# Queries and keys projected in mid step, other work spread one item behind each head, x loaded early

## The chip, the cores and the metric

One core of a Trainium2 chip. The time is that of the device for one execution, in microseconds. The kernel before took 964.03 us, the median of three runs (961.75 to 965.27).

## The reference

```python
x = x + attention(layernorm(x))     # 32 batches x 256 tokens x 128, 16 heads of depth 8
x = x + mixture(layernorm(x))

q, k, v = heads(xn @ wq), heads(xn @ wk), heads(xn @ wv)
weights = softmax(q @ k.T / sqrt(8))
attention = concat(weights @ v) @ wo + bo

probs = softmax(flat @ router_w.T)              # 8 experts, the two best of each token
out = sum over e: square(relu(flat @ w_fc[e].T)) @ w_proj[e].T * combine[:, e:e+1]
out = out + square(relu(flat @ shared_fc.T)) @ shared_proj.T       # 8192 tokens, d_ff 512
```

## The kernel before

The program has one hand-written stream of instructions for each engine, with semaphores between them. Its first part is attention with the routing, its second the mixture of experts (8 tiles of 512 tokens with the shared weights, 39 routed tiles, 8 shared ones), its third adds up the parts and stores.

Attention is a pipeline over batches. Step t, from -3 to 33, handles different batches in different stages; each step has 16 slots h, one for each head:

- batch t + 3: VectorE takes the statistics of x (`stats_in`, two BN_STATS, and `mean_variance`, two BN_AGGR); GpSimd normalises x (`normalise_in`) and adds the bias bo to it.
- batch t + 2: TensorE turns the normalised x (`xnT_use`) and projects queries and keys into one bank (`project_qk`). Both are needed to nearly full precision, so they are split into three bf16 parts each: ScalarE copies the first (`q_hi`), VectorE subtracts (`qk_left`), ScalarE copies the second (`qk_mid`), GpSimd subtracts for the third (`qk_lo`). SP stores the parts to DRAM.
- batch t + 1: SP loads them back as stacks of 48 rows, six pairs of parts by depth 8 (`q_stack`, `k_stack`); TensorE projects v.
- batch t: for each head TensorE multiplies the scores (L643, twice) and VectorE takes the row maximum (`row_max`, L1050). The scores go round three PSUM banks (`S_BANK`).
- batch t - 1: the maxima are split in bf16 parts too (`split_max`, four small operations), turned (`maxT`) and put as three further rows under the stacks.
- batch t - 2: the same product turned (L666), which with those rows gives scores less maximum; ScalarE takes the exp (L877); TensorE multiplies by v with a column of ones (`pv`, L677).
- batch t - 3: the heads are turned (`oT`), divided (`reciprocals`, `normalise`), turned (`concT_use`), projected (`project_o`), and added to x plus bo (`residual`); statistics of the result (`stats_out`).
- batch t - 4 and older: `normalise_out` on GpSimd, `xn2T_use`, router logits, and in groups of four batches the 30 links of the routing chain on VectorE, set by `LINK_SLOT` to slots of steps with t % 4 = 0, 1 and the first of 2, and the scatter of rows on GpSimd (t - 10).

The turned x, v, maxima, second normalised x, concatenated heads and the product with wo share the bank ps_shared in turn (`SHARED_USES` counts the turns). Queries and keys share ps_turn with `oT`.

The slots are written out in each engine's `step(t)`. A step of TensorE before, with slot numbers: x turned before 0, v before 3, `oT` behind 4, maxima before 5, the second x before 7, heads before 8, wo before 10, router behind 10, q and k before 12; the pv products behind 1, 2, 5, 6, 9, 10, 13, 14. ScalarE copies q and k before the exp of slot 12 and the second part behind that of slot 14; VectorE subtracts before the maximum of slot 13. A batch of x is loaded alone, 128 KB, into a ring of 8 (`x_in`).

Ahead of step -3 SP loads x of batches 0 and 1, the weights, bo; then filler rows, the shared weights and a fill of the last slot rows. TensorE and GpSimd wait for all weights and bo.

## Time and profile before

| | |
|---|---|
| median of three runs | 964.03 us |
| profiled execution | 964.48 us |
| its span, first to last instruction | 962.8 us |
| busy: TensorE, its weight loads | 882.2, 571.1 us |
| busy: VectorE, ScalarE, GpSimd | 740.9, 579.8, 510.1 us |
| mean granted clock of TensorE | 0.946 of 2.4 GHz |
| first scores | 27.22 us |
| last row maximum ends | 531.94 us |

Busy is the union of the time that an engine's instructions take; idle time before an instruction is shown in brackets with what ended it. A granted clock of 1.00 is 2.4 GHz, 0.50 is 1.2.

### The profile page before, as it was taken

Reading aid. Unit: us, or ns where it says so; the run is one execution under the profiler, and the core shown is the slowest. Engines: PE = TensorE matmul, PEld = TensorE weight load, DVE = VectorE, ACT = ScalarE, POOL = GpSimd, SP = SyncE. Lnnn points to the kernel's source line nnn. Section 1 sums busy time; section 2 is a strip of 40 time slices with the busy share of each in tenths; the row PEclk is TensorE's granted clock in tenths of the full one; section 3 lists DMA queues with packets and bytes.
Section 4 is the critical chain, followed back from the end, with each engine's and each line's share of the span. In section 5 each row is a group of like instructions: output and inputs, shape, how many; then the busy total and the mean of one; then the engine's idle time right before and its main releaser. Section 6 shows DMA issues by size and latency. Waiting matters only on the chain.

```text
span 962.8 us, 22324 instructions
## 1 busy us (share of the span) xinstructions
PE 882.2 (92%) x7696; PEld 571.1 (59%) x7696; DVE 740.9 (77%) x1786; ACT 579.8 (60%) x1164; POOL 510.1 (53%) x657
## 2 busy tenths in 40 slices
PE   2789999999898999999989988999999999999995
PEld 1334444444443444444434347799999999999985
DVE  2779989899998898989998437777777777777673
ACT  2157877687776777867777643345555454545541
POOL 5132433466665665656653426505555555555497
PEclk9569999899999999999999769899999999999998
DMA  5646354545454545453542002525555554554286
GB/s 124 140 91 146 98 121 106 125 117 137 120 133 118 136 121 133 116 138 101 147 109 63 26 12 75 172 66 166 156 156 169 146 173 147 166 150 143 65 276 218
DMA packets 108692, 123.28 MB, mean 128 GB/s; under 512 B 13798, under 2 KB 81510, under 8 KB 108582
## 3 DMA queue, kind: packets, MB, share of 16 engines
q1 hardware_dynamic: 99494, 102.70, 40.6%
q0 software_dynamic: 9088, 19.15, 6.4%
q8 instruction: 64, 1.05, 0.5%
q14 instruction: 46, 0.38, 0.1%
HBM read 69.91 MB, written 51.00 MB: 126 GB/s over the span
## 4 chain that ended last, share of the span: by engine, by line
PE 70%; DVE 12%; issue 5%; POOL 5%; ACT 4%; DMA 2%; SPq 1%; POOLq 0%; DVEq 0%
PE ps_o L677 13%; PE ps_s L643 11%; PE ps_s L801 10%; DVE neg_max L1050 6%; PE ps_st L817 6%; PE ps_o L817 5%; PE ps_turn L817 5%; PE ps_st L801 3%; PE ps_turn L689 2%; PE ps_shared L632 2%; POOL row_place L598 2%; PE ps_shared L712 2%; DVE qk_place L1045 2%; PE ps_shared L783 2%; PE ps_o L723 2%
## 5 line engine op out<-in xcount | busy, mean ns | idle before, releaser
L1050 DVE TENSOR_REDUCE neg_max<-ps_s 128x2 f32<-128x512 f32 x512 | 342.1, 684 | 62.6 <-PE ps_s L643 57.3
L877 ACT ACTIVATE prob_place<-ps_st 128x512 f32<-128x512 f32 x512 | 293.4, 600 | 68.7 <-PE ps_st L666 64.8
L643 PE MATMUL ps_s<-k_place,place 48*128 48x256 bf16 x1024 | 192.0, 286 | 36.7 <-DVE neg_max L1050 20.4
L589 POOL DMA_INDIRECT pair_rows<-x_place,mark_row x156 | 149.7, 960 | 140.9 <-DVE mark_row L1237 76.9
L666 PE MATMUL ps_st<-place,k_place 51*128 51x256 bf16 x1024 | 190.6, 283 | 2.4 <-ACT prob_place L877 2.4
L677 PE MATMUL ps_o<-prob_place,v_aug 128*32 128x256 f32 x2048 | 174.0, 414 | 0.7 <-ACT prob_place L877 0.7
L945 ACT ACTIVATE k_place<-prob_place 128x512 f32<-128x512 f32 x148 | 93.2, 631 | 124.4 <-DVE prob_place L1220 116.1
L643 PEld LDWEIGHTS ps_s<-k_place,place 48*128 48x128 bf16 x1024 | 63.9, 96 | 154.0 <-DVE neg_max L1050 96.0
L544 POOL DMA_INDIRECT slot_rows<-row_place,choice_row x128 | 126.0, 984 | 38.6 <-issue 31.8
L1220 DVE TENSOR_SCALAR prob_place<-ps_s 128x512 f32<-128x512 f32 x165 | 113.5, 691 | 10.2 <-PE ps_s L801 5.4
L527 POOL TENSOR_TENSOR rstd<-mv,eps_sb 128x2 f32<-128x2 f32 x64 | 12.7, 198 | 199.3 <-DVE mv L1038 196.1
L801 PE MATMUL ps_s<-xT_parts,fc_parts 128*128 128x512 f32 x351 | 90.2, 401 | 0.0
L945 ACT ACTIVATE prob_place<-prob_place 128x512 f32<-128x512 f32 x72 | 45.4, 631 | 58.5 <-DVE prob_place L1220 54.1
L677 PEld LDWEIGHTS ps_o<-prob_place,v_aug 128*32 128x32 f32 x2048 | 41.5, 111 | 59.1 <-issue 37.0
L666 PEld LDWEIGHTS ps_st<-place,k_place 51*128 51x128 bf16 x1024 | 62.0, 95 | 14.1 <-ACT prob_place L877 9.9
L801 PEld LDWEIGHTS ps_s<-xT_parts,fc_parts 128*128 128x128 f32 x351 | 63.1, 189 | 11.6
L563 POOL TENSOR_TENSOR qk_place<-qk_place 128x512 bf16<-128x512 f32 x32 | 37.0, 1156 | 56.6 <-ACT qk_place L916 56.6
L1210 DVE TENSOR_TENSOR fc_parts<-place,fc_parts 128x512 fp32r<-128x512 f32 x39 | 27.0, 692 | 44.5 <-ACT fc_parts L936 44.5
L817 PE MATMUL ps_o<-place,prob_place 128*128 128x128 f32 x416 | 48.6, 275 | 0.0
L817 PE MATMUL ps_turn<-place,k_place 128*128 128x128 f32 x416 | 48.6, 275 | 0.0
L817 PE MATMUL ps_st<-place,k_place 128*128 128x128 f32 x416 | 48.6, 275 | 0.0
L817 PEld LDWEIGHTS ps_turn<-place,k_place 128*128 128x128 f32 x416 | 47.5, 192 | 0.1
(163 smaller groups left out, 1451.1 us busy)
## 6 DMA issues: line engine op xcount, KB each, us to landing
k_parts<-qk_place SPq DMA_DIRECT2D x96, 128.0 KB
place<-q_parts SPq DMA_DIRECT2D x64, 192.0 KB, 3.8
k_place<-k_parts SPq DMA_DIRECT2D x64, 192.0 KB, 4.3
place<-slot_rows SPq DMA_DIRECT2D x39, 272.0 KB, 3.3
place<-in_w_fc SPq DMA_DIRECT2D x39, 256.0 KB, 3.1
place<-in_w_proj SPq DMA_DIRECT2D x39, 256.0 KB, 2.7
row_place<-pair_rows SPq DMA_DIRECT2D x32, 256.0 KB, 3.4
q_parts<-qk_place SPq DMA_DIRECT2D x32, 192.0 KB
```

Source lines behind the costliest of these rows:

```text
L544: pool.indirect_dma_start(out=slot_rows, out_offset=bass.IndirectOffsetOnAxis(choice_row[:, b // U % 2, r, at:at + 1], 0), in_=rows[:, b % ...
L563: pool.tensor_tensor(qk_parts[:, b % 2, 2, :, :], qk_rest[:, :, :], qk_parts[:, b % 2, 1, :, :], ALU.subtract).then_inc(qk_lo_ready, 1)
L589: pool.indirect_dma_start(out=pair_rows, out_offset=bass.IndirectOffsetOnAxis(mark_row[:, j % V, q:q + 1], 0), in_=y[:, j % V, q, :], in_o ...
L643: done = pe.matmul(ps_s[S_BANK[h]][:, q, :], q_stack[part, b % U, h // 2, q * P:(q + 1) * P], k_stack[part, b % U, h // 2, :], start=True, ...
L666: done = pe.matmul(ps_st[h % 2][:, k, :], k_stack[part, b % U, g // 2, k * P:(k + 1) * P], q_stack[part, b % U, g // 2, :], start=True, st ...
L677: last = pe.matmul(ps_o[32 * j:32 * j + 32, 0:S], v_aug[:, b % U, k, 4 * g + j, second:second + 2, :].rearrange("p a c -> p (a c)"), probs ...
L801: last = pe.matmul(ps_h[f][:, :], weights, xT_parts[:, b % V, a, :], start=n == 0, stop=n == len(PRODUCTS) - 1)
L817: last = pe.matmul(ps_y[b % V][:, q, :], hid[b % V][:, f, q * P:(q + 1) * P], proj_sb[:, f, :] if j is None else proj[:, j % V, f, :], sta ...
L877: act.activation(probs[:, other(h) % 8, :, :], ps_st[h % 2][:, :, :], ACT.Exp, scale=SCALE).then_inc(exp_done, 1)
L945: act.activation(hid[b % V][:, f, :], relu[:, f % 2, :], ACT.Square).then_inc(hid_done, 1)
L1050: dve.tensor_reduce(neg_max[:, b % 2, :, h], ps_s[S_BANK[h]][:, :, :], AX.X, ALU.max, negate=True).then_inc(max_done, 1)
L1220: dve.tensor_scalar(relu[:, f % 2, :], ps_h[f][:, :], 0.0, None, ALU.max).then_inc(relu_done, 1)
```

## The change

- The order in a step comes from tables (`AT`, `PV_AT`, `ACT_AT`, `DVE_AT`: name, slot). The scores of a head come first in each slot on TensorE, the exp on ScalarE, the maximum on VectorE, other work behind it. q is projected in slot 7, k in slot 8.
- x is loaded straight to x1_all in eleven groups (`X_GROUPS`: step, first batch, last): 0; 1; 2 to 9; 10 to 17; then pairs, every other step from step 2. The groups with a step below 0 have their statistics in the slots 8 and on of that step, one batch each; the pairs in slot 10 of two steps. The add and power for the reciprocal deviation are taken once for a group.
- SP's start is reordered: the weights of q and k have a semaphore of their own, bo comes before wv, wo and the router; filler, shared weights and slot fill are issued behind step 0 (`load_late`).
- GpSimd's step runs x's normalisation, then the second one (now of batch t - 4), then the third part of q and k, then the scatter. The statistics behind the residual are taken in the next step.
- The split of the shared weights moves from step 1 to steps 3 and 4.
- The mixture's y no longer shares room with x.

```diff
+    X_GROUPS = [(-3, 0, 1), (-3, 1, 2), (-2, 2, 10), (-1, 10, 18), (2, 18, 20), (4, 20, 22),
+                (6, 22, 24), (8, 24, 26), (10, 26, 28), (12, 28, 30), (14, 30, B)]
+    WIDEST = max(last - first for _, first, last in X_GROUPS)
+
+    def x_group(b):
+        return [first <= b < last for _, first, last in X_GROUPS].index(True)
...
-    SHARED_USES = [("xnT", 2), ("v", 1), ("mT", -1), ("xn2T", -4), ("concT", -3), ("wo", -3)]
...
+    AT = {"xnT": 1, "v": 4, "oT": 4, "mT": 5, "q": 7, "k": 8, "xn2T": 9, "concT": 11, "route": 12, "count": 12, "wo": 13}
+    PV_AT = [(5, 7), (10, 11), (14, 15), (1, 2)]
+    ACT_AT = {"qk_hi": 8, "qk_mid": 10, "o": 12, "last_o": 2}
+    DVE_AT = {"split": 1, "reciprocals": 4, "normalise": 4, "qk_left": 9, "residual": 14, "stats": 16, "variance": 17}
+
+    SHARED_LAG = {"xnT": 2, "v": 1, "mT": -1, "xn2T": -4, "concT": -3, "wo": -3}
...
-            def load_x(b):
-                if not 0 <= b < B:
-                    return
-                wait(sp, xn1_ready, b - 1)
-                if b >= XR:
-                    wait(sp, shared_free, shared_after(b - XR + 3, "wo"))
-                sp.dma_start(x_in[:, b % XR, :, :], x_batch(b)).then_inc(x_loaded[b % 2], 16)
-
-            for b in range(2):
-                load_x(b)
-            for w, src in ((wq_sb, wq), (wk_sb, wk), (wv_sb, wv), (wo_sb, wo), (router_sb, router_w)):
...
+            def load_group(n):
+                _, first, last = X_GROUPS[n]
+                sp.dma_start(x1_all[:, first:last, :, :], x_batches(first, last)).then_inc(x_loaded[n], 16)
...
+            load_group(0)
+            for w, src in ((wq_sb, wq), (wk_sb, wk)):
+                sp.dma_start(w[:, :], src).then_inc(qk_weights_loaded, 16)
+            load_group(1)
+            sp.dma_start(bo_sb[:, :], bo.rearrange("(a n) -> a n", a=1).broadcast_to([P, D])).then_inc(consts_loaded, 16)
+            for w, src in ((wv_sb, wv), (wo_sb, wo), (router_sb, router_w)):
                 sp.dma_start(w[:, :], src).then_inc(consts_loaded, 16)
...
+            load_group(2)
...
+            def load_late():
...
+                sp.dma_start(fc_sb[:, :], shared_fc).then_inc(shared_loaded, 16)
+                sp.dma_start(proj_sb[:, :, :], shared_proj).then_inc(shared_loaded, 16)
+                sp.wait_ge(no_rows_ready, 1)
+                fill_slots(E * ROOM)
...
-                if t + 4 >= 2:
-                    load_x(t + 4)
+                for n in range(3, len(X_GROUPS)):
+                    if X_GROUPS[n][0] == t + 1:
+                        load_group(n)
...
                 step(t)
+                if t == 0:
+                    load_late()
...
 
+            def rstd_in(n):
+                _, first, last = X_GROUPS[n]
+                wait(pool, mv1_ready, last)
+                pool.tensor_tensor(rstd1[:, first:last, :], mv1[:, first:last, :, 1], eps_sb[:, 0:last - first, :],
+                                   ALU.add).then_inc(eps1_added, 1)
+                wait(pool, eps1_added, n + 1)
+                pool.tensor_tensor(rstd1[:, first:last, :], rstd1[:, first:last, :], minus_half[:, 0:last - first, :],
+                                   ALU.pow).then_inc(rstd1_ready, 1)
...
-                wait(pool, mv1_ready, b + 1)
+                wait(pool, rstd1_ready, x_group(b) + 1)
...
+                pool.tensor_tensor(centred1[:, :, :], x1_all[:, b, :, :],
+                                   mv1[:, b, :, 0:1].broadcast_to([P, QB, D]), ALU.subtract).then_inc(centred1_ready, 1)
...
-                normalise(mv1, centred1, rstd1, xn1[:, b % 2, :, :], x_in[:, b % XR, :, :],
-                          rstd1_steps, b).then_inc(xn1_ready, 1)
...
+                wait(pool, centred1_ready, b + 1)
+                pool.tensor_tensor(xn1[:, b % 2, :, :], centred1[:, :, :],
+                                   rstd1[:, b, :].unsqueeze(2).broadcast_to([P, QB, D]), ALU.mult).then_inc(xn1_ready, 1)
+                if b == 0:
+                    pool.wait_ge(consts_loaded, 16 * 4)
+                pool.tensor_tensor(x1_all[:, b, :, :], x1_all[:, b, :, :],
...
             for t in range(FIRST, DRAIN):
+                for n in range(len(X_GROUPS)):
+                    if X_GROUPS[n][1] == t + 3:
+                        rstd_in(n)
+                normalise_in(t + 3)
+                normalise_out(t - 4)
+                qk_lo(t + 2)
                 scatter(t - 10)
-                normalise_in(t + 3)
-                qk_lo(t + 2)
-                normalise_out(t - 3)
+            normalise_out(B - 2)
...
-            pe.wait_ge(consts_loaded, 16 * 6)
...
-            def project_qk(t):
+            def project_q(t):
...
+                wait(pe, qk_rest_ready, b)
+                if b == 0:
+                    pe.wait_ge(qk_weights_loaded, 16 * 2)
                 pe.matmul(ps_qk[:, 0, :], wq_sb[:, :], xnT[:, b % 2, :], start=True, stop=True)
...
+            def project_k(t):
+                b = t + 2
                 pe.matmul(ps_qk[:, 1, :], wk_sb[:, :], xnT[:, b % 2, :], start=True, stop=True,
                           skip_group_check=True).then_inc(qk_done, 1)
...
-                on = {d: 0 <= t + d < B for d in (2, 1, 0, -1, -2, -3, -4)}
-                if t == 1:
+                if t == 3:
                     act.wait_ge(shared_loaded, 32)
                     act.activation(sfc_parts[:, 0, :], fc_sb[:, :], ACT.Copy).then_inc(sfc_hi_ready, 1)
                 for h in range(H):
-                    if h == 0 and on[2]:
+                    if on(t - 2):
+                        exp(t - 2, h)
...
+                    if h == ACT_AT["qk_hi"] and on(t + 2):
+                        q_hi(t)
+                    if h == ACT_AT["qk_mid"] and on(t + 2):
+                        qk_mid(t)
...
-                    if h == 12 and on[2]:
-                        q_hi(t)
-                    if on[-2]:
-                        exp(t - 2, h)
-                    if h == 14 and on[2]:
-                        qk_mid(t)
...
+            def group_stats(n, slot):
+                _, first, last = X_GROUPS[n]
+                b = first + slot
+                if not first <= b < last:
+                    return
+                stats_in(b)
+                if b > first:
+                    mean_variance_in(b - 1)
+                if b == last - 1:
+                    mean_variance_in(b)
...
-                on = {d: 0 <= t + d < B for d in (3, 2, 0, -1, -3)}
                 if t == 1:
                     route_constants()
+                if t == 4:
                     dve.wait_ge(sfc_hi_ready, 1)
                     dve.tensor_tensor(sfc_parts[:, 1, :], fc_sb[:, :], sfc_parts[:, 0, :],
                                       ALU.subtract).then_inc(sfc_ready, 1)
...
                 for h in range(H):
+                    if on(t):
+                        row_max(t, h)
                     for g, n in links_at(t, h):
                         link(g, n)
-                    if h < 4 and on[-1]:
-                        split_max(t, h)
-                    if h == 5 and on[-3]:
+                    if 0 <= h - DVE_AT["split"] < 4 and on(t - 1):
+                        split_max(t, h - DVE_AT["split"])
+                    if h == DVE_AT["reciprocals"] and on(t - 3):
                         reciprocals(t - 3)
-                    if h == 6 and on[-3]:
+                    if h == DVE_AT["normalise"] and on(t - 3):
                         normalise(t - 3)
-                    if h == 13 and on[2]:
+                    if h == DVE_AT["qk_left"] and on(t + 2):
                         qk_left(t)
-                    if h == 10 and on[3]:
-                        stats_in(t + 3)
-                    if h == 11 and on[3]:
-                        mean_variance(stats1, stats1_done, mv1, mv1_ready, xn1_ready, t + 3)
-                    if h == 11 and on[-3]:
-                        residual(t - 3)
-                    if h == 12 and on[-3]:
-                        stats_out(t - 3)
-                    if on[0]:
-                        row_max(t, h)
-                if on[-3]:
-                    mean_variance(stats2, stats2_done, mv2, mv2_ready, xn2_ready, t - 3)
+                    at = due(DVE_AT, "residual", t, h)
+                    if at is not None and on(at - 3):
+                        residual(at - 3)
+                    at = due(DVE_AT, "stats", t, h)
+                    if at is not None and on(at - 3):
+                        stats_out(at - 3)
+                    at = due(DVE_AT, "variance", t, h)
+                    if at is not None and on(at - 3):
+                        mean_variance_out(at - 3)
+                    for n in range(len(X_GROUPS)):
+                        if X_GROUPS[n][0] < 0:
+                            group_stats(n, (t - X_GROUPS[n][0]) * H + h - 8)
+                        elif h == 10:
+                            group_stats(n, t - X_GROUPS[n][0])
```

TensorE in the middle of a plain step; ps_s are the scores, ps_st the turned product, ps_o pv, ps_turn<-qk_place the projections of q and k. Before, from slot 11:

```order
L643 MATMUL ps_s<-k_place,place 128x256
L666 MATMUL ps_st<-place,k_place 128x256
L643 MATMUL ps_s<-k_place,place 128x256
L666 MATMUL ps_st<-place,k_place 128x256
L624 MATMUL ps_turn<-qk_place,wq_sb 128x256
L625 MATMUL ps_turn<-qk_place,wk_sb 128x256
L643 MATMUL ps_s<-k_place,place 128x256
L666 MATMUL ps_st<-place,k_place 128x256
L643 MATMUL ps_s<-k_place,place 128x256
```

After, from the pv of slot 7:

```order
L721 MATMUL ps_o<-prob_place,v_aug 32x256 x4
L663 MATMUL ps_turn<-qk_place,wq_sb 128x256
L687 MATMUL ps_s<-k_place,place 128x256
L710 MATMUL ps_st<-place,k_place 128x256
L687 MATMUL ps_s<-k_place,place 128x256
L710 MATMUL ps_st<-place,k_place 128x256
L667 MATMUL ps_turn<-qk_place,wk_sb 128x256
L687 MATMUL ps_s<-k_place,place 128x256
```

The two projections stood back to back; now the scores and turned products of slot 8 stand between them, and q follows a pv.

VectorE at the start, from its first statistics on: stats and mv are those of x, qk_place<-ps_turn is `qk_left`, neg_max the maxima of step 0. Before:

```order
L1024 BN_STATS stats<-x_place 128x6 x2
L1038 BN_AGGR mv<-stats 128x2 x2
L1024 BN_STATS stats<-x_place 128x6 x2
L1038 BN_AGGR mv<-stats 128x2 x2
L1045 TENSOR_TENSOR qk_place<-ps_turn,qk_place 128x512
L1024 BN_STATS stats<-x_place 128x6 x2
L1038 BN_AGGR mv<-stats 128x2 x2
L1045 TENSOR_TENSOR qk_place<-ps_turn,qk_place 128x512
L1050 TENSOR_REDUCE neg_max<-ps_s 128x2 x10
```

After:

```order
L1069 BN_STATS stats<-x_all 128x6 x2
L1075 BN_AGGR mv<-stats 128x2 x2
L1069 BN_STATS stats<-x_all 128x6 x2
L1107 TENSOR_TENSOR qk_place<-ps_turn,qk_place 128x512
L1069 BN_STATS stats<-x_all 128x6 x2
L1075 BN_AGGR mv<-stats 128x2 x2
...
L1075 BN_AGGR mv<-stats 128x2 x4
L1069 BN_STATS stats<-x_all 128x6 x2
L1107 TENSOR_TENSOR qk_place<-ps_turn,qk_place 128x512
L1069 BN_STATS stats<-x_all 128x6 x2
```

The statistics of one batch of the 1 MB group now stand before each of the first two subtractions, and those of seven more behind each.

SP at the start, from the third load. Before:

```order
L388 DMA wk_sb<-in_wk 128x128
L388 DMA wv_sb<-in_wv 128x128
L388 DMA wo_sb<-in_wo 128x128
L388 DMA router_sb<-in_router_w 128x8
L389 DMA bo_sb<-in_bo 128x128
L393 DMA k_place<-filler 3x64x128 x2
L396 DMA fc_sb<-in_shared_fc 128x512
L397 DMA proj_sb<-in_shared_proj 128x512
L400 DMA slot_rows<-no_rows 128x544
L383 DMA x_place<-in_x 128x256
L431 DMA q_parts<-qk_place 128x3x256
```

After:

```order
L405 DMA wk_sb<-in_wk 128x128
L401 DMA x_all<-in_x 128x256
L407 DMA bo_sb<-in_bo 128x128
L409 DMA wv_sb<-in_wv 128x128
L409 DMA wo_sb<-in_wo 128x128
L409 DMA router_sb<-in_router_w 128x8
L401 DMA x_all<-in_x 128x8x256 x2
L453 DMA q_parts<-qk_place 128x3x256
```

Filler, fc, proj and slots are gone from here, and two loads of eight batches stand ahead of the first store of parts.

## Rows read from the trace of the kernel before

**Rows 1.** The page's head.

```profile
span 962.8 us, 22324 instructions
```

**Rows 2.** Stretches: length, busy time per engine with instructions, PEclk, DMA share, GB/s.

```profile
27.22:39.99 12.77, 10.89 (x42) 4.40 (x42) 10.87 (x21) 2.13 (x4) 3.78 (x6) 0.50 0.53 119
sum 26.31, PE 22.51 PEld 9.04 DVE 23.34 ACT 4.50 POOL 7.65; mean PE 11.26 PEld 4.52 DVE 11.67 ACT 2.25 POOL 3.82
99.81:115.05 15.24, 14.54 (x157) 6.74 (x158) 13.60 (x33) 12.05 (x27) 5.87 (x11) 1.00 0.48 115
161.19:177.54 16.35, 14.94 (x173) 7.13 (x173) 15.52 (x50) 12.33 (x28) 5.92 (x11) 1.00 0.50 108
177.54:196.13 18.59, 17.32 (x157) 7.82 (x156) 14.27 (x36) 12.31 (x27) 9.54 (x15) 0.82 0.45 110
290.40:308.26 17.86, 16.42 (x174) 7.44 (x174) 15.64 (x50) 12.33 (x28) 9.86 (x15) 0.90 0.47 115
308.26:324.24 15.98, 14.53 (x157) 6.72 (x158) 14.00 (x36) 12.14 (x27) 9.36 (x15) 1.00 0.54 127
sum 64.80, PE 60.04 PEld 27.65 DVE 58.26 ACT 48.66 POOL 39.35; mean PE 15.01 PEld 6.91 DVE 14.57 ACT 12.17 POOL 9.84
597.00:897.00 300.00, 294.20 (x2057) 269.20 (x2056) 219.03 (x441) 152.76 (x259) 157.99 (x164) 0.99 0.50 149
```

The first sum is that of steps 0 and 1 (27.22 to 53.53), the second that of steps 16 to 19 (274.68 to 339.48). Columns of busy time: PE, PEld, DVE, ACT, POOL.

**Rows 3.** TensorE in step 5 (start, length, idle before); one row of all waits.

```profile
103.57 0.65 PE L689 MATMUL ps_turn<-ident,o_sb 128*128 128x128 f32 x4 [0.20 <-ACT o_sb L884]
110.72 0.27 PE L643 MATMUL ps_s<-k_place,place 48*128 48x256 bf16 x1
...
110.92 0.70 PE L624 MATMUL ps_turn<-qk_place,wq_sb 128*128 128x256 f32 x2
PEld ps_shared L705 <- ACT xn2T_all L889: 12.9, 30, 0.4
```

**Rows 4.** Timelines of VectorE and GpSimd in step 5, and all of L1065.

```profile
100.33 0.58 DVE L1059 CAST m_parts<-neg_max 128x32 bf16<-128x32 f32 x1
108.97 0.48 DVE L1024 BATCH_NORM_STATS2 stats<-x_place 128x6 f32<-128x128 f32 x2
110.20 0.24 DVE L1038 BATCH_NORM_AGGREGATE mv<-stats 128x2 f32<-128x6 f32 x2
99.72 1.16 POOL L563 TENSOR_TENSOR qk_place<-qk_place 128x512 bf16<-128x512 f32 x1 [1.66 <-ACT qk_place L916]
L1065 DVE CAST m_parts<-m_rest x32: 161/165/542, 42.7 to 533.0; 128x32 bf16<-128x32 f32 x32
```

**Rows 5.** Timeline of step 0 around the projections of q and k.

```profile
36.90 0.69 DVE L1050 TENSOR_REDUCE neg_max<-ps_s 128x2 f32<-128x512 f32 x1 [0.93 <-PE ps_s L643]
38.84 0.60 PE L643 MATMUL ps_s<-k_place,place 48*128 48x256 bf16 x2 [1.56 <-DVE neg_max L1050]
```

**Rows 6.** Timeline of the start; then a row of the waits, with count and longest.

```profile
3.80 0.25 DVE L1038 BATCH_NORM_AGGREGATE mv<-stats 128x2 f32<-128x6 f32 x2
7.12 0.19 POOL L527 TENSOR_TENSOR rstd<-mv,eps_sb 128x2 f32<-128x2 f32 x1 [3.18 <-DMA bo_sb<-in_bo]
13.26 0.69 DVE L1045 TENSOR_TENSOR qk_place<-ps_turn,qk_place 128x512 f32<-128x512 f32 x1 [8.33 <-ACT qk_place L863]
15.87 1.46 SPq L431 DMA_DIRECT2D q_parts<-qk_place  x3
PE ps_s L643 <- DMA k_place<-k_parts: 8.7, 1, 8.7
```

**Rows 7.** DMA issues on SP; from the view of DMAs, 0 to 27 us: KB, us to landing; GB/s in 40 slices.

```profile
4.55 1.74 SPq L393 DMA_DIRECT2D k_place<-filler  x2
7.39 0.43 SPq L400 DMA_DIRECT2D slot_rows<-no_rows  x1
slot_rows<-no_rows SPq DMA_DIRECT2D x1, 272.0 KB, 6.1
GB/s 0 0 67 226 198 168 119 23 45 82 37 99 312 134 126 123 291 250 77 34 0 0 0 0 24 289 267 197 250 139 0 79 279 219 164 194 165 123 126 179
```

176 lines of the change are left out of this document (92 added, 84 removed).

## The prediction

> **What bounds the kernel now.** I read the page first, then the busy time by stretch, then the timelines of one step and of the start. The page gives the span [rows 1]; the profiled execution took 964.48 us, 1.7 more than its span, and stands 0.45 us above the median of 964.03. The sum below is made against 964.5.
>
> The mixture phase, from 597 to 897 us, has TensorE busy 294.20 of 300.00 us [rows 2], and the change leaves its code alone (its y buffer only gets a place of its own). Behind it GpSimd sums and the output is stored, also unchanged. So what can move is the attention phase: a start until the first scores at 27.22 us, 32 steps with scores, two steps and a few ends without them.
>
> In a plain step (99.81 to 115.05) TensorE is busy 14.54 of 15.24 us, VectorE 13.60, ScalarE 12.05 [rows 2]. TensorE is the bound, with 0.70 us idle. One idle piece stands in its timeline, 0.20 for ScalarE's copy of o; its weight loader is also held by the copy of xn2T, 12.9 us in 30 steps, of which I take a third, 0.15 a step, as TensorE's own idle [rows 3]. The rest are short waits for an exp or for a row maximum that frees a score bank.
>
> From step 8 on one step in four is plain. In the other three VectorE also runs links of the routing chain. The cycle from 274.68 to 339.48 takes 64.80 us where four plain ones are 60.96. VectorE is busy 58.26 in it, against 4 x 13.60 = 54.40. The second step has TensorE at half clock for part of it (mean 0.90); its counterpart at full clock, from 161.19, took 16.35. So of 3.84 us above plain, 1.5 is clock and 2.3 is 3.9 us of VectorE work: 0.6 us lost per us of it. The step from 177.54 took 18.59 at mean clock 0.82 where its counterpart from 308.26 took 15.98: another 2.6 [rows 2].
>
> **Part 1, the first statistics leave the steps.** Now each step from 0 to 28 holds one pair of BN_STATS, 0.48 us, and one of BN_AGGR, 0.24: 0.72 on VectorE [rows 4]. After, batches 2 to 17 get theirs before the first scores, and 18 to 31 in steps 2 to 15, all by X_GROUPS. Steps 0, 1 and 16 to 28 lose 0.72 each; steps 2 to 15 keep it. From step 16 on a cycle loses 4 x 0.72 = 2.9 us of VectorE work (a little less in the last). At 0.6 that is 1.7 per cycle, and it can't give back much more than the 2.3 that the links cost, so 1.8. Four cycles: -7.2.
>
> **Part 2, the spread in a step.** The same instructions run, so TensorE's 14.54 stays, plus one more change between bf16 scores and fp32 work, because q and k are no longer back to back: after the scores of 110.72 the projection starts 0.20 later, where matmuls of scores follow each other at 0.11 [rows 3]; with the way back I take +0.15. Against it: xn2T and concT now lie two heads apart, so the 0.15 goes; the last o copy moves a head ahead and the v projection lies before oT, so the 0.20 goes. Net -0.2 per step. What is late next is the projection of q at head 7, which waits for the normalisation of heads that VectorE does at head 4. It is covered by three heads of TensorE work; if VectorE were a full three heads behind, it would cost nothing more, since the score banks would stop TensorE there anyway. On ScalarE the second copy of q and k (0.62) now waits between exp 10 and exp 11 for a 0.68 subtraction; if late it stops the scores of head 13 for some 0.3, which I count inside the 0.2. Below nothing too is excluded by no row, so this item spans +0.5 to -0.7 (all idle gone) per step. Steps 3 to 31, 29 of them: -5.8.
>
> **Part 3, the clock.** Half clock costs 1.5 in each of the four late cycles and 2.6 once in step 10. Where the clock falls is where VectorE had held TensorE up. Bounds are all kept and all gone; I take half: -3.0 and -1.3. The Trainium skill (TensorE: Matmul & The Clock Gate, "A second HAM failure mode: psum-queue depth-cycling") tells of a kernel in which short idles between groups of matmuls, through the PSUM banks, made the clock swing. The trace agrees in that the plain step stays at 1.00 while steps after link work fall to 0.90 and 0.82; by that rule alone the item would be nearer 8.6 than 4.3.
>
> **Part 4, steps 0 and 1.** Here ScalarE is nearly free. VectorE is busy 23.34 of their 26.31 us [rows 2]. Around the pair q, k VectorE idles 0.93 and then TensorE 1.56 [rows 5]; this burst is taken apart. VectorE loses 0.72 in both and in step 1 the subtraction of the shared weights, 128x512 like the one of 13.26 with 0.69 [rows 6]. Together 2.1 of work and up to 3 of idle; TensorE, at half clock and busy 22.51 of 26.31, allows 3.8; I take -2.0. The subtraction comes back in step 4 and its 0.6 copy on ScalarE in step 3: +0.4, by the 0.6 per us above. Routing constants stay.
>
> **Part 5, the start.** Now GpSimd starts on x only when bo, the last of eight loads, has landed: its first add, at 7.12, is released by that DMA [rows 6]. After, it needs only x and its statistics, done at 3.80 + 0.25 [rows 6]: 7.12 - 4.1 = 3.0 us earlier, and its next four operations are the same. So the store of q could be issued at 15.87 - 3.0 = 12.9. But two things now stand in between. VectorE's order has the statistics of batch 2 ahead of the first subtraction of q and k, and these wait for a load of 1 MB, eight batches. And a second such MB is issued ahead of all stores on SP's queue. Their size against time: filler (2 x 48 KB), fc and proj (256 each) and slots (272), 880 KB, were issued from 4.55 and the last landed at 7.39 + 6.1 = 13.49 [rows 7], 98 KB/us; the best slice of the start moved 312 GB/s [rows 7]. One MB is then 3.4 to 10.4 us. Nearest is the stretch of the small loads at 2.0 to 4.1 us, 226, 198 and 168 GB/s in slices of 0.68 us: about 200, so 5.2 us. The ninth load (0.43 of SP for each, as for the slots [rows 7]) is issued at about 4.6, and its bytes queue behind the weights until about 6: first MB in at 11.2, second at 16.4. Then the subtraction, now at 13.26 [rows 6], runs at 11.7, and the store is issued at 14.3; its bytes move from 16.4, which is where they move now (15.87 and on). By this rate the gain is only 0.1 to 0.5; at 250 GB/s it is 2.1, at 312 it is 3.0; at 98 the second MB is in at 26.8 and the first scores are some 10 later. I take -1.3. Filler, fc, proj and slots move behind step 0, where their 3.3 us of issue time on SP (4.55 to 7.82 now [rows 7]) stand ahead of the loads for step 2. Of all k_parts loads only the first is waited for, 8.7 us [rows 6], so nothing, at worst 2.
>
> **The sum.** -7.2 - 5.8 - 4.3 - 2.0 + 0.4 - 1.3 = -20.2; 964.5 - 20.2 = 944.3, so 944. The other GpSimd reorder (scatter last in a step, second normalisation a step later) has slack: its batches are used nine heads on, and GpSimd is busy 39.35 of the cycle's 64.80 [rows 2]. Nothing for it. The ends after step 31 keep their order but for a few hundred ns; nothing.
>
> **Rivals.** (a) The 2 MB of x hold back the first stores: the start is 10 later, not 1.3 earlier, 944 + 11.3 = 955. For it: the 98 KB/us. Against: 200 and more just before.
>
> (b) The steps give nothing: TensorE's idle is only moved, because VectorE and ScalarE need 13.60 and 12.05 of any 15 us and each wait needs only one of them late. Then parts 4 and 5 remain: 964.5 - 2.9 = 961.6, say 961.
>
> (c) Slower. The cast of the split took 0.58 at 100.33 and ended as GpSimd's 1.16 us subtraction did (99.72 + 1.16), while the median of its twin two heads on is 0.17 [rows 4]. After, GpSimd does both normalisations early in the step, where the four split operations lie, and the scatters spill into it. If all four are held for up to 0.58 - 0.17 = 0.41, less the one that is held now, VectorE gets 1.2 more per step. At full price over 30 steps that is +36 against -20.2: 980. It decides from 0.67 us per step on. The Trainium skill (SBUF — State Buffer, "SBUF: two separate sides") states that VectorE and GpSimd share one port pair as an exclusive lock, held for a whole instruction; this trace agrees in the one cast. Against: that twin's median stands although GpSimd normalises beside it in every step, and only casts that start inside a GpSimd operation are held.
>
> **Chances.** The forecast 0.67, (a) 0.13, (b) 0.12, (c) 0.08. The likeliest one's own range is 933 to 954. About 0.5%, 5 us, is what a measurement of this kernel can tell. (b) lies within it or just beyond; a third of it is counted as faster. So faster 0.84, same 0.08, slower 0.08. The range takes in the forecast, (a) and most of (b): 931 to 963.
>
> **What would show it.** The first BN pair of batch 2 near 11.7 and first scores near 26; steps 0 and 1 near 24.3 together; plain steps near 15.0; cycles from step 16 near 61.4 where now 64.8, with mean clock at 1.00 in about half of the second steps; the mixture phase unchanged. Casts of 0.58 several times a step would show (c), idle of TensorE still near 0.7 with new releasers (b). I would be wrong if the row maximum is still what TensorE waits for in steps 16 to 28.

## Result and the profile after

The changed kernel takes 921.39 us, the median of 4 runs (920.04 to 922.27), against 963.39 for the kernel before in the same set of runs: a ratio of 0.9562 with a 95% interval of 0.9539 to 0.9585. The forecast of 944 and its range of 931 to 963 both missed: the change gives 42 us, about twice the forecast. The profiled execution took 920.76 us, its span is 919.0.

The page's head, and the stretches that answer to [rows 2] (columns as there: length, busy time with instructions of PE, PEld, DVE, ACT and POOL, PEclk, DMA share, GB/s):

```profile
span 919.0 us, 22242 instructions
```

```profile
24.90:36.94 12.04, 10.50 (x42) 4.29 (x44) 9.58 (x16) 1.99 (x4) 2.56 (x5) 1.00 0.53 125
36.94:54.61 17.67, 11.81 (x46) 4.24 (x44) 12.74 (x30) 2.37 (x5) 4.28 (x6) 1.00 0.89 196
112.57:127.03 14.46, 14.46 (x160) 6.45 (x157) 13.21 (x31) 12.19 (x27) 5.88 (x7) 1.00 0.46 112
261.78:321.42 59.64, 58.51 (x645) 26.23 (x642) 55.94 (x143) 49.18 (x107) 38.72 (x52) 1.00 0.53 128
276.51:292.30 15.79, 14.99 (x176) 6.87 (x174) 15.54 (x46) 12.43 (x28) 10.68 (x15) 1.00 0.51 128
483.82:497.12 13.30, 12.71 (x152) 5.36 (x148) 12.23 (x28) 10.73 (x23) 5.98 (x8) 1.00 0.08 24
497.12:509.37 12.25, 12.04 (x116) 4.90 (x114) 6.21 (x32) 10.59 (x23) 6.23 (x10) 1.00 0.08 27
509.37:521.80 12.43, 12.27 (x128) 5.18 (x126) 4.84 (x22) 10.37 (x23) 6.09 (x9) 1.00 0.08 26
560.00:860.00 300.00, 297.93 (x2092) 272.52 (x2091) 219.59 (x442) 152.01 (x258) 156.94 (x163) 0.99 0.48 143
```

Rows one and two are steps 0 and 1: 29.71 us where they were 26.31; the clock of 1.00 printed there was not the granted one, which the last section takes up. Row three is a plain step, batch 6, still with first statistics in it: 14.46 us, and TensorE has no idle time left. Row four is the cycle of steps 16 to 19, 59.64 where it was 64.80, and row five its second step: 15.79 where it was 17.86 at mean clock 0.90. The last row is the mixture phase. The three ahead of it are step 31 and the two steps behind it, which have no row in [rows 2]. In the kernel before they were:

```profile
517.49:531.90 14.41, 12.78 (x150) 5.42 (x148) 12.57 (x29) 11.31 (x24) 5.98 (x8) 1.00 0.07 22
531.90:545.48 13.58, 12.12 (x114) 4.93 (x114) 6.34 (x32) 10.64 (x24) 9.25 (x14) 0.94 0.08 25
545.48:566.56 21.08, 19.71 (x126) 6.90 (x126) 3.60 (x19) 10.80 (x23) 5.83 (x8) 0.50 0.04 14
```

The last of them ran wholly at 1.2 GHz: 126 matmuls that keep TensorE busy for 19.71 us, where as good as the same ones take 12.27 after. Putting the spans side by side, stretch by stretch ("moved" and "forecast" are after less before):

| Stretch | before | after | moved | forecast |
|---|---|---|---|---|
| to the first scores | 27.22 | 24.90 | -2.3 | -1.3 |
| steps 0 and 1 | 26.31 | 29.71 | +3.4 | -2.0 |
| step 2 | 16.72 | 15.03 | -1.7 | 0 |
| steps 3 to 30 | 447.24 | 414.18 | -33.1 | -16.9 (with step 31) |
| step 31 to the last exp | 49.07 | 37.98 | -11.1 | 0 |
| the rest | 396.24 | 397.20 | +1.0 | 0 |
| span | 962.8 | 919.0 | -43.8 | -20.2 |

The start, from the timelines of GpSimd, VectorE and SP's queue (start, length, what; GpSimd's first power of the late group stands second):

```profile
12.83 1.15 POOL L590 TENSOR_TENSOR qk_place<-qk_place 128x512 bf16<-128x512 f32 x1 [2.56 <-ACT qk_place L962]
...
17.56 2.91 POOL L567 TENSOR_TENSOR rstd<-rstd,minus_half 128x16 f32<-128x16 f32 x1
...
22.55 1.15 POOL L590 TENSOR_TENSOR qk_place<-qk_place 128x512 bf16<-128x512 f32 x1
```

Batch 0's third parts of q and k are done at 14.0, and their store is issued then (forecast 14.3); those of batch 1 come at 22.55, since the power over 16 numbers a partition and the normalisation of batch 2 stand ahead. And this is what makes step 1 long, TensorE's waits from 24 to 56 us (total, times, longest) and SP's queue:

```profile
PE ps_s L687 <- DMA k_place<-k_parts: 8.9, 1, 8.9
PE ps_s L687 <- DVE neg_max L1112: 3.8, 7, 0.7
PE ps_s L687 <- DMA place<-mT: 3.6, 1, 3.6
```

```profile
39.26 1.74 SPq L419 DMA_DIRECT2D k_place<-filler  x2
41.05 0.55 SPq L422 DMA_DIRECT2D fc_sb<-in_shared_fc  x1
41.64 0.42 SPq L423 DMA_DIRECT2D proj_sb<-in_shared_proj  x1
42.11 0.43 SPq L413 DMA_DIRECT2D slot_rows<-no_rows  x1
...
45.04 1.52 SPq L444 DMA_DIRECT2D place<-mT  x2
```

The small rows of maxima of batch 0 (12 KB twice) are issued at 45.04 behind the late loads, and TensorE waits for them until 54.61. I had looked only for k_parts in the waits and had counted the late loads at nothing, at worst 2.

### The profile page after: what moved, and what is told of

The parts are those of the page before. It is cut to its first block, busy times and chain, and to the rows that moved or that the text cites. A ratio compares the mean times of both kernels' runs of the same rounds, so it can differ in the third digit from the quotient of the medians.

```text
span 919.0 us, 22242 instructions
## 1 busy us (share of the span) xinstructions
PE 861.4 (94%) x7696; PEld 556.8 (61%) x7696; DVE 737.4 (80%) x1786; ACT 582.9 (63%) x1164; POOL 501.3 (55%) x615
## 4 chain that ended last, share of the span: by engine, by line
PE 68%; DVE 14%; issue 6%; POOL 6%; DMA 2%; SPq 1%; ACT 1%; POOLq 0%; DVEq 0%
PE ps_s L687 11%; PE ps_o L721 11%; PE ps_s L847 10%; DVE neg_max L1112 6%; PE ps_st L863 6%; PE ps_o L863 5%; PE ps_turn L863 5%; PE ps_st L847 3%; POOL row_place L635 2%; PE ps_turn L667 2%; PE ps_turn L663 2%; PE ps_st L710 2%; PE ps_shared L829 2%; POOL x_all L640 2%; PE ps_o L767 1%
## 5 line engine op out<-in xcount | busy, mean ns | idle before, releaser
L626 POOL DMA_INDIRECT pair_rows<-y,mark_row x156 | 149.8, 960 | 141.2 <-DVE mark_row L1299 77.1
L721 PE MATMUL ps_o<-prob_place,v_aug 128*32 128x256 f32 x2048 | 163.8, 392 | 0.1
L687 PEld LDWEIGHTS ps_s<-k_place,place 48*128 48x128 bf16 x1024 | 60.5, 95 | 141.3 <-DVE neg_max L1112 65.4
L710 PEld LDWEIGHTS ps_st<-place,k_place 51*128 51x128 bf16 x1024 | 59.2, 94 | 9.0 <-ACT prob_place L923 4.0
L863 PEld LDWEIGHTS ps_st<-place,k_place 128*128 128x128 f32 x416 | 47.6, 192 | 0.1
```

The source lines that it names most:

```text
L626: pool.indirect_dma_start(out=pair_rows, out_offset=bass.IndirectOffsetOnAxis(mark_row[:, j % V, q:q + 1], 0), in_=y[:, j % V, q, :], in_o ...
L687: done = pe.matmul(ps_s[S_BANK[h]][:, q, :], q_stack[part, b % U, h // 2, q * P:(q + 1) * P], k_stack[part, b % U, h // 2, :], start=True, ...
L710: done = pe.matmul(ps_st[h % 2][:, k, :], k_stack[part, b % U, g // 2, k * P:(k + 1) * P], q_stack[part, b % U, g // 2, :], start=True, st ...
L721: last = pe.matmul(ps_o[32 * j:32 * j + 32, 0:S], v_aug[:, b % U, k, 4 * g + j, second:second + 2, :].rearrange("p a c -> p (a c)"), probs ...
L863: last = pe.matmul(ps_y[b % V][:, q, :], hid[b % V][:, f, q * P:(q + 1) * P], proj_sb[:, f, :] if j is None else proj[:, j % V, f, :], sta ...
```

## Experiments

The theory after the result, S: what gives the time is the spread over the heads. It removes nearly all idle time of TensorE in every step, and with it the falls of its clock, in the steps and behind step 31. The rivals: the first statistics leaving the steps, the new start, GpSimd's order, and a clock that merely follows other waits. Four kernels ran beside the kernel before at 963.08 us, four at 963.42, three at 964.00 and one at 964.02.

### late_at_4: the late loads behind step 4

```
 def load_filler():   behind step 0, as in the change
     ...
 def load_late():     fc, proj, empty slots: now behind step 4
...
+                if t == 4:
+                    load_late()
```

Their copy and subtraction move to steps 7 and 8.

> The changed kernel with the loads of the shared weights and the slot fill issued behind step 4 instead of step 0 (the filler rows stay behind step 0), and their split in steps 7 and 8. In the trace of the changed kernel step 1 lasts 17.67 us, with a wait of 3.62 for the DMA of the maxima's rows, issued at 45.04 behind filler, fc, proj and slots. If these late loads hold it up, step 1 falls to about 12.7 to 14 and the time by 3 to 4.5 us, to about 917.5. If it is the load of the stacks and of x alone, step 1 stays near 17 and the time near 921.

Measured: 919.16 us (917.94 to 920.22), 2.2 below the changed kernel. TensorE's waits over the same stretch, 24 to 56 us:

```profile
PE ps_s L691 <- DMA k_place<-k_parts: 8.6, 1, 8.6
PE ps_s L691 <- DVE neg_max L1116: 4.5, 9, 0.7
```

The wait for mT is gone; steps 0 to 2 take 42.17 us (24.36 to 66.53) against 44.74. Step 1 alone gains 4.0, and step 2 gives 1.4 back, because it now runs mostly while the clock is still at 1.2 GHz, before it rises at some 60 us. So the late loads cost 2.6 us by the steps. The 3 to 4.5 expected for this kernel leave out what step 2 gives back. Without the late loads steps 0 and 1 take 25.7 us, and TensorE still waits 3.8 us for row maxima in them, as it does in the changed kernel.

### stats_in_steps: the first statistics back in every step

```
+    LOADS = X_GROUPS
+    X_GROUPS = [(max(b - 4, FIRST), b, b + 1) for b in range(B)]
```

Loads stay in the groups of the changed kernel; statistics and rstd are made batch by batch.

> The changed kernel, x loaded early as there, but the statistics and the reciprocal deviation of x taken batch by batch again, one batch in each of steps 0 to 27 (slot 10). Theory A, that the spread over the slots took TensorE's idle time away and with it the clock's falls: plain steps stay near 14.5, link cycles grow by at most 2 us each over four cycles, clock mostly full, time 922 to 930. Theory B, that VectorE's lighter load did it: steps 16 to 28 go back to 15.2 and more, with clock falls, time 935 to 945.

Measured: 919.24 us (917.63 to 920.22). A plain step, and the late cycle of steps 16 to 19:

```profile
114.59:129.06 14.47, 14.47 (x162) 6.47 (x158) 13.36 (x33) 12.20 (x27) 5.96 (x11) 1.00 0.43 99
261.81:321.16 59.35, 58.47 (x644) 26.25 (x641) 57.18 (x159) 49.27 (x107) 39.95 (x56) 1.00 0.52 128
```

VectorE is busy 57.18 of 59.35 us, and the cycle is no longer than in the changed kernel (59.64), which has none of these statistics there. My largest term, -7.2, is nothing here; the kernel is below even the range of theory A. With GpSimd's old order they are not free, as the kernel combined shows below.

### slots_as_before and both_undone: the tables of heads undone

```
-    AT = {"xnT": 1, "v": 4, "oT": 4, "mT": 5, "q": 7, "k": 8, "xn2T": 9, "concT": 11, "route": 12, "count": 12, "wo": 13}
-    PV_AT = [(5, 7), (10, 11), (14, 15), (1, 2)]
-    ACT_AT = {"qk_hi": 8, "qk_mid": 10, "o": 12, "last_o": 2}
-    DVE_AT = {"split": 1, "reciprocals": 4, "normalise": 4, "qk_left": 9, "residual": 14, "stats": 16, "variance": 17}
+    AT = {"xnT": 0, "v": 2, "oT": 4, "mT": 4, "q": 11, "k": 11, "xn2T": 6, "concT": 7, "route": 10, "count": 10, "wo": 9}
+    PV_AT = [(5, 6), (9, 10), (13, 14), (1, 2)]
+    ACT_AT = {"qk_hi": 11, "qk_mid": 14, "o": 10, "last_o": 2}
+    DVE_AT = {"split": 0, "reciprocals": 4, "normalise": 5, "qk_left": 12, "residual": 10, "stats": 11, "variance": 15}
```

both_undone has the edit of stats_in_steps as well.

> The changed kernel with the tables set to the slots of the kernel before as nearly as they can say it (q and k both in slot 11, wo in 9, heads in 7, second x in 6, v in 2, q's and k's subtraction in slot 12), statistics early as in the changed kernel. Theory A: plain steps back at 15.2, clock falls back in the second steps of the cycles and in the ends, time 945 to 958. Theory B: steps from 16 on stay short, time 925 to 935.

> Both of the last two: slots as before and statistics of x batch by batch, with the early loads and the reordered start kept. Both theories: near the kernel before, 955 to 965; what it is under it is the worth of the start and of the rest of the reorder, for which the trace shows -0.6 us up to the first scores of batch 3. How far it lies above the sum of the two single losses tells whether statistics and slots stand in for one another.

Measured: 1114.96 us (1110.18 to 1121.92) and 1115.89 (1097.61 to 1118.33). Neither theory had this. TensorE's largest wait in total, and GpSimd in one step:

```profile
PE ps_shared L741 <- POOL row_place L605: 76.8, 20, 5.5
```

```profile
319.93 1.16 POOL L590 TENSOR_TENSOR qk_place<-qk_place 128x512 bf16<-128x512 f32 x1 [13.93 <-ACT qk_place L962]
321.25 1.05 POOL L557 DMA_INDIRECT slot_rows<-row_place,choice_row  x1 [0.17 <-issue]
```

GpSimd's new order is normalisations, third parts of q and k, scatter. With ScalarE's second copy of q and k back at head 14, GpSimd stands 13.93 us at the third parts; the scatter and the next step's normalisations queue behind, and the transpose of the second of them (xn2T, head 6 in these tables) waits up to 5.5 us. That GpSimd's order is what makes these two so slow is borne out by the next kernel, which has the same tables with the old order and takes 140 us less. These two don't price the spread. The next one does, together with gpsimd_order.

### slots_and_gpsimd: tables and GpSimd's order undone

```
             for t in range(FIRST, DRAIN):
                 ...
-                normalise_in(t + 3)
-                normalise_out(t - 4)
-                qk_lo(t + 2)
                 scatter(t - 10)
+                normalise_in(t + 3)
+                qk_lo(t + 2)
+                normalise_out(t - 3)
```

> The changed kernel with all four tables of heads as in the kernel before and GpSimd's order as in the kernel before (scatter, first normalisation, parts of q and k, second normalisation without the step of lag). The new start, the loads and statistics of x by groups, and the late loads stay. Theory S (the spread of work over the heads is what removed TensorE's idle and with it the clock falls): the plain step is back at 15.2 us with 0.7 idle, the clock falls in the late cycles and the half clock after step 31 are back, 950 to 960. Rival L (the gain was in the start and in the way x is loaded and normalised): the plain step stays at 14.5, 919 to 925. Rival N (the first statistics, gone from the late steps, would have given 7 to 9 of my 20 us if the spread had not): 944 to 950 with plain steps of 15.0.

Measured: 974.46 us (973.34 to 976.59), ratio to before 1.0115 (1.0061 to 1.0169). A step and the cycle of steps 16 to 19:

```profile
136.99:152.28 15.29, 14.49 (x162) 6.73 (x158) 13.13 (x35) 12.09 (x27) 8.14 (x10) 1.00 0.56 123
284.83:348.90 64.07, 58.47 (x646) 27.33 (x642) 56.37 (x143) 48.96 (x107) 38.57 (x52) 1.00 0.46 119
```

The idle of 0.8 per step is back. The cycle takes 64.07 us at full clock, with first statistics gone from it; the 64.80 of [rows 2] had them and a fall of the clock. The two steps behind step 31 are back at 13.6 and 21.5 us, the second at clock 0.50:

```profile
555.50:576.95 21.45, 19.72 (x126) 6.91 (x126) 3.82 (x20) 11.16 (x24) 6.19 (x9) 0.50 0.05 15
```

Rivals L and N fall. That it is 11 us slower than the kernel before wasn't expected; 5.2 of it lie in steps 0 to 2 (48.18 against 43.03), where the late loads still stand, and the rest was not taken apart. One thing of the change stays in this kernel and in all that follow: inside a slot the scores, the exp and the row maximum still come first. By itself that gives nothing here; whether the tables need it was not tried.

### gpsimd_order: only GpSimd's order undone

The edit above with the changed kernel's tables, but "stats" and "variance" at 15.

> The changed kernel with only GpSimd's order as in the kernel before (scatter ahead of the normalisations, second normalisation at the end of its own step; the second statistics and their mean in head 15). All slots of TensorE and ScalarE are the new ones. Theory S: the order on GpSimd has slack with these slots, 918 to 924, plain steps of 14.5. Rival G (it is GpSimd's new order that keeps VectorE's casts or the transposes from waiting): plain steps of 15.0 or more, 935 to 960.

Measured: 918.83 us (916.12 to 919.29).

```profile
126.48:140.94 14.46, 14.46 (x160) 6.46 (x157) 13.48 (x35) 12.19 (x27) 8.19 (x10) 1.00 0.58 131
259.93:318.92 58.99, 58.46 (x646) 26.25 (x642) 55.54 (x143) 49.18 (x107) 38.54 (x52) 1.00 0.53 129
```

GpSimd's order isn't the gain. Set against slots_and_gpsimd, which has the same order, the same start and the same loads, it prices the spread: 0.83 us in the plain step, 5.1 in a cycle at full clock on both sides, 55.6 us in all. TensorE's busy time in the cycle is the same to 0.01 us, so the 5.1 is idle time alone. The 55.6 is more than the 42 that the whole change gives, because slots_and_gpsimd is slower than the kernel before; it is the price of these tables against those, not a share of the 42.

### qk_late, front_back_in_place, late_half_in_place: the spread in three parts

Each is gpsimd_order with one part of the tables undone.

```
# qk_late
"q": 11, "k": 11, "qk_hi": 11, "qk_mid": 14, "qk_left": 12
# front_back_in_place
"xnT": 0, "v": 2, "mT": 4, "split": 0
# late_half_in_place
"xn2T": 6, "concT": 7, "route": 10, "count": 10, "wo": 9, "o": 10
"normalise": 5, "residual": 10, "stats": 11, PV_AT = [(5, 6), (9, 10), (13, 14), (1, 2)]
```

> As gpsimd_order, and the projections of q and k together at head 11 again, their copies at heads 11 and 14 and the subtraction at head 12, everything else spread. It tells the effect of the one burst of q and k from the rest of the spread. If the burst makes the idle (theory S1): plain steps of 15.0 to 15.3, clock falls back, 940 to 955. If the other moves do (S2: v, oT, mT, xn2T and the PV groups apart): plain steps of 14.5 to 14.7 and 920 to 928.

> As gpsimd_order (918.83 us), with the first quarter of the step back in its old heads: transpose of xn at head 0, projection of v at 2, transpose of the row maxima at 4, their split on VectorE from head 0 on. The projections of q and k stay apart at heads 7 and 8. If this quarter made the idle of the plain step (theory F): plain steps of 15.0 to 15.3 and 935 to 950. If it did not (theory H, it was the later part): plain steps of 14.5 and 918 to 923.

> As gpsimd_order (918.83 us), with the output path and the groups of PV back in their old heads: transpose of the second normalisation at head 6, concT 7, routing logits 10, output projection 9, residual 10, its statistics 11, normalise 5, copy of o 10, PV at 5 and 6, 9 and 10, 13 and 14. Theory H (this part made the idle): plain steps of 15.0 to 15.3, a clock fall in some of the late cycles or behind step 31, 940 to 965. Theory F: plain steps of 14.5, 918 to 925. If each of the two kernels loses little and slots_and_gpsimd loses 55, the moves only work together.

Measured: qk_late 928.42 us (923.12 to 931.06), front_back_in_place 933.74 (933.19 to 934.73), late_half_in_place 969.03 (959.15 to 973.37). A plain step of each, in this order, one fence for a kernel, and behind it the second step behind step 31 of late_half_in_place:

```profile
133.45:147.88 14.43, 14.29 (x160) 6.60 (x157) 13.28 (x35) 11.97 (x27) 8.18 (x11) 1.00 0.57 131
162.32:181.68 19.36, 17.78 (x176) 7.84 (x173) 15.78 (x52) 12.71 (x28) 5.15 (x9) 0.82 0.44 98
```

```profile
115.21:130.21 15.00, 14.74 (x160) 6.50 (x157) 13.49 (x31) 12.09 (x27) 5.06 (x8) 1.00 0.48 108
```

```profile
131.90:147.61 15.71, 14.47 (x159) 6.52 (x157) 13.32 (x35) 12.54 (x26) 8.19 (x10) 1.00 0.52 120
550.41:571.50 21.09, 19.71 (x126) 6.91 (x126) 3.81 (x20) 10.80 (x24) 5.36 (x9) 0.50 0.04 12
```

Putting q and k back together leaves the plain step at 14.43. It even saves TensorE 0.17 us of busy time, which is the price of the extra changeover that I had put at 0.15. What it costs (9.6 us by the medians; the two profiled spans, 929.2 and 914.4, lie 14.8 apart) lies elsewhere: 1.9 in the start, 4.9 in steps 0 to 2, 3.1 in step 9 (second row of the first fence), where the clock fell, and the rest in small pieces. So q and k apart in mid step, the first move of the title, gives nothing in a plain step. The front costs 14.9 us by the medians, 0.4 to 0.5 a step, and half of that is TensorE's busy time (14.74 against 14.46). The late half costs 50.2 us, most of the 55.6, and with it alone undone the half clock behind step 31 is back. It costs 1.25 a plain step, more than all three parts together in slots_and_gpsimd: with PV at 5, 6, 9 and 10 and xn2T, concT, q, k, wo and logits all at 6 to 10, it makes a denser burst than the kernel before had. The medians of the last two lie outside what was expected for either theory. The three parts add up to 74.7 us alone and 55.6 together, so they are not independent. Where TensorE then stands, from its timeline of late_half_in_place in that step, and VectorE's wait, from the waits of the same step:

```profile
132.80 0.27 PE L686 MATMUL ps_s<-k_place,place 48*128 48x256 bf16 x1 [0.50 <-DVE neg_max L1111]
145.51 0.27 PE L686 MATMUL ps_s<-k_place,place 48*128 48x256 bf16 x1 [0.59 <-ACT prob_place L922]
```

```profile
DVE neg_max L1111 <- PE ps_s L686: 2.1, 5, 0.7
```

From the starts of the score matmuls, heads 5 to 10 of a plain step of that kernel take 1.27 us each and heads 11 to 15 only 0.66. A row maximum takes 0.69 and an exp 0.60. In the dense heads VectorE waits for TensorE, 2.1 us; in the thin ones TensorE waits for VectorE at 0.50 and for ScalarE at 0.59. In the changed kernel VectorE waits 1.2 us in its plain step and TensorE not at all.

### before_busy_drain: the clock behind step 31

The kernel before, with work added only behind step 31:

```
+            def spare_scores(h, q):
+                b = B - 1
+                part = slice(h % 2 * HALF, h % 2 * HALF + KR)
+                pe.matmul(ps_s[S_BANK[h]][:, q, :], q_stack[part, b % U, h // 2, q * P:(q + 1) * P],
+                          k_stack[part, b % U, h // 2, :], start=True, stop=True, skip_group_check=True)
...
+                        if t >= B:
+                            spare_scores(h, q)
```

> The kernel before with more work on TensorE and none less: in the two steps behind step 31, and nowhere else, the 32 score matmuls of a step are run again on batch 31 into the score banks, whose contents nobody reads any more. Theory C (the half clock of 27 us behind step 31 comes from TensorE's idle there): the clock stays full, the second of these steps shrinks from 21.1 us to about 13 to 14, the kernel takes 955 to 957 though it does more. Rival W (the step is long because of ScalarE's and VectorE's work, and the clock follows from it): no gain, 963 to 970.

Measured: 957.24 us (951.56 to 958.81), ratio 0.9927 (0.9901 to 0.9953). The three stretches that answer to those of the kernel before:

```profile
517.79:532.25 14.46, 12.50 (x148) 5.31 (x146) 12.63 (x30) 11.28 (x23) 5.98 (x8) 1.00 0.07 22
532.25:545.80 13.55, 12.46 (x150) 5.54 (x150) 6.31 (x31) 10.63 (x24) 9.09 (x13) 1.00 0.08 26
545.80:559.57 13.77, 12.25 (x156) 5.38 (x156) 3.61 (x19) 10.59 (x24) 4.83 (x7) 1.00 0.06 21
```

The clock stays full. More matmuls, 156 against 126, are done in 13.77 us instead of 21.08. Theory C holds, W falls: of the 11.1 us that the change gives in this part, 7.3 are the clock. The other 3.8 go with the tables too, though their mechanism was not taken apart: step 31 and the two behind it take 49.73 us in slots_and_gpsimd and 37.94 in gpsimd_order.

### combined and late_and_gpsimd: the harmless edits put together

> The changed kernel with the three edits that did no harm alone: shared weights and empty slots issued behind step 4 instead of behind step 0 (alone 919.16), the first statistics batch by batch in the steps (alone 919.24), GpSimd's order as before (alone 918.83). If the gains add: 921.4 less 2.2, 2.1 and 2.6 is 914.5; if they share one cause (waits of the first steps): 917 to 919.

Measured: 920.55 us (918.22 to 921.84). Neither forecast held; the gains don't add. With statistics in the steps and GpSimd's old order, the cycle of steps 16 to 19 takes 60.07 us:

```profile
260.05:320.12 60.07, 58.54 (x644) 26.26 (x642) 57.56 (x159) 49.29 (x107) 39.49 (x56) 1.00 0.52 129
```

So the statistics went back to their groups:

> The changed kernel with two of the three edits of combined, whose gains lie in different steps of the traces: shared weights and slots behind step 4 (steps 0 to 3 shorter by 2.6) and GpSimd's order as before (59.0 instead of 59.6 us per late cycle). The first statistics stay by groups, since with them in the steps the late cycle was 60.1. If the two add: 916 to 917. If they don't: 918.5 to 921.

Measured: 916.08 us (914.32 to 917.48), ratio to before 0.9502 (0.9477 to 0.9526). It is the fastest; its interval lies below that of the changed kernel.

```profile
25.19:67.39 42.20, 36.98 (x210) 14.11 (x211) 33.60 (x68) 15.51 (x31) 9.37 (x13) 0.58 0.55 125
258.89:317.88 58.99, 58.46 (x645) 26.27 (x642) 55.54 (x143) 49.18 (x107) 38.53 (x52) 1.00 0.52 129
```

Steps 0 to 2 are short as in late_at_4, the cycle is short as in gpsimd_order: here the two gains add. Against combined, the same kernel with the statistics in the steps, it is 4.5 us faster and 1.1 a cycle: with this order on GpSimd the first statistics do have a price. The 0.6 per cycle may be GpSimd's order or the second statistics at head 15 rather than 16; that wasn't separated.

## Why the prediction was wrong

The direction was right and the size was half. The step of the sum that missed by most is Part 2, the spread; next come the ends, put at nothing, and Part 1, which missed the other way. That the sum came to half of what was measured is luck: without the -7.2 of Part 1, which the change doesn't give, it is -13.0, under a third. And the range stopped at 931, though the prediction's own far ends for Parts 2 and 3 (29 times -0.7, and -8.6) would have taken its sum to 925.5.

- **Part 1, statistics.** Forecast -7.2, measured nothing (stats_in_steps, 919.24 against 921.39); 4.5 in the one pair with GpSimd's old order. The 0.6 us lost per us of VectorE work was read from a kernel whose TensorE and VectorE already waited for one another in every step. Once the order lets both run, VectorE has room for it: 57.18 busy of 59.35. The 0.6 was also read too high: of the 2.3 us that it is made from, 0.4 is TensorE's own work, since a step with links has 173 matmuls and 14.94 us of busy time against 157 and 14.54 [rows 2].
- **Part 2, the spread.** Forecast -0.2 per step, with -0.7 (all idle gone) as the far end. It is -0.78, 14.46 against 15.24: the far end happened. I added up the idle pieces that a timeline named and gave back a changeover. But the 0.70 was read in the first view already, and slots_and_gpsimd against gpsimd_order shows that the order of the tables is worth all of it: 0.83 in a plain step, 5.1 per late cycle. The changeover (0.15 forecast, 0.17 measured) was right. By 28 steps, 0.78 is 21.8 of the 33.1 us in steps 3 to 30.
- **Part 3, the clock.** I took half; between the rise at some 62 us and 556 us, in the profiled execution, all falls are gone. At the prices of that part this is 8.6, not 4.3. The Trainium skill (TensorE: Matmul & The Clock Gate, "A second HAM failure mode: psum-queue depth-cycling") tells of a kernel whose clock swings because TensorE idles shortly and often between groups of matmuls. Set beside the sum, and not in it, it was the better guide. The trace agrees, with steps that have no idle time all at 1.00 and step 32 of the kernel before losing its clock after idle pieces of 0.7 us and less. But idle time does not always bring a fall: slots_and_gpsimd keeps 1.00 through a cycle of 64.07 us in which TensorE is idle for 5.6. Which pieces matter stays open.
- **The ends**, counted at nothing. I looked for a change of order there and never at the clock: step 33 before ran at 0.50 throughout, its length 21.08. From step 31 to the last exp the change gives -11.1, the second largest piece of the result; 7.3 of it is the clock, by before_busy_drain, and that stood in the trace.
- **Part 4 and the late loads.** Forecast -2.0, with late loads at nothing; measured +3.4. Step 0 did shrink, 12.77 to 12.04. But the -2.0 itself failed too: without the late loads steps 0 and 1 take 25.7 us in late_at_4, 0.6 less than before, for TensorE's wait for row maxima in them only moved, 3.8 us in seven pieces where it was 3.4 in three. Step 1 grew, 13.54 to 17.67, and 3.6 of it is the wait for mT, behind the late loads on the same queue. The Trainium skill (DMA: Bandwidth & Descriptors, "Queues, rings and completion order") states that each DMA engine takes descriptors in ring order; the trace agrees, in that the two loads of 12 KB issued from 45.04 held TensorE until 54.61, and without the 784 KB of fc, proj and slots ahead of them they held it not at all.
- **Part 5, the start.** Forecast -1.3, measured -2.3; the third parts ran at 12.83 where 14.70 was before. The two MB of x did not hold the first stores back.
- **Rivals.** (a) and (b) did not come. (c), GpSimd holding VectorE's casts, did not either: the plain step shrank, and the four split operations have medians of 0.17 to 0.18 us, with 0.73 the longest single one.

One thing stays open in the size of it: executions of the kernel before differ by some 1.5%. Beside the first four kernels two of its runs had a mean clock of 0.985 and took 951.45 and 954.29 us, while 963.9 and 964.22 went with 0.946. The mean clock alone doesn't order them, though: 963.08 went with 0.972, and the changed kernel takes 922.02 us at 0.991 and 922.27 at 0.967. In which execution the clock falls, and why, was not tried; it also widens the intervals above.

## What to carry to other kernels

When, as here, the bounding engine is busy 95% and its neighbours 80 to 90%, look at the work per slot, not only at sums: slots richer than the neighbours' service time make them wait, and thinner ones make the bound wait. Price an even spread at all of the idle time in a plain step, and add what the clock lost through it. Look at PEclk in every stretch, ends and drains included. And when bulk loads are moved, list every small transfer issued behind them in the next ten microseconds, with who waits for each.

## What the hardware showed that I had not expected

- Extra matmuls that nobody reads made a kernel faster by 6.2 us (957.24 against 963.42), since they kept the clock at 2.4 GHz through one step.
- The clock fell behind small idle pieces. In the kernel before it fell at 543.8 us, for 27 us. In the 12 us ahead of that, TensorE's timeline shows three idle pieces, 0.43, 0.15 and this one:

```profile
542.28 0.39 PE L666 MATMUL ps_st<-place,k_place 51*128 51x256 bf16 x2 [0.71 <-ACT prob_place L877]
```

  In the changed kernel the timeline of the same step names no idle piece, and TensorE is busy 12.04 of its 12.25 us.
- GpSimd's power over 2, 4 and 16 numbers a partition, all its executions in the changed kernel (least, median, most):

```profile
L567 POOL TENSOR_TENSOR rstd<-rstd,minus_half x11: 708/1040/2914, 4.5 to 428.8; 128x4 f32<-128x4 f32 x7, 128x2 f32<-128x2 f32 x2, 128x16 f32<-128x16 f32 x2
```

  That is 0.16 us for each further number, 2.91 for 16, while it adds or multiplies 256 numbers in 0.61. One power over 16 numbers takes about half of what eight over 2 would (8 x 0.71 = 5.7 us, an estimate), but it is in one piece: at the start it stands 2.91 us ahead of batch 1's third parts.
- In the changed kernel the view of stretches prints PEclk 1.00 for steps 0 and 1, but its first record of the clock is the rise at some 62 us. The matmuls show which it was: the projection of k took 714 ns a matmul at 45 to 50 us and 431 at 62 to 64. The same step 0 in gpsimd_order, whose profile has the earlier records, prints 0.50:

```profile
24.99:37.04 12.05, 10.51 (x43) 4.29 (x44) 9.59 (x16) 1.99 (x4) 2.24 (x4) 0.50 0.50 117
```

  So a mean clock holds this too: 0.992 in the changed kernel's profile and 0.970 in that one, with the same length of this step (12.04 and 12.05).
